# Mask sums in runs of four pairs, and two tile slots instead of three for g

## What was changed

TOGETHER goes from eight runs of two pairs to four runs of four in each of the groups 2 to 7. Behind the rows' stage the mask sums have the raw slots 0 to 3 and g has slots 4 and 5, where each had three; the first two g tiles instead of three are loaded by SyncE in the rows' stage, and every later one is loaded behind to_hi of the pair two before it, instead of three.

```diff
-    TOGETHER = [2] * (PG // 2)
+    TOGETHER = [4] * (PG // 4)
+    RAWG = 2
...
-        return k % (RAW // 2)
+        return k % (RAW - RAWG)
...
-                t, i = ("g", p), RAW // 2 + p % (RAW // 2)
+                t, i = ("g", p), RAW - RAWG + p % RAWG
...
-                    for p in range(RAW // 2):
+                    for p in range(RAWG):
                         load_adj(sp, "g", p)
...
                     to_hi(p - 1)
-                    if p - 1 + RAW // 2 < NPAIR:
-                        load_adj(act, "g", p - 1 + RAW // 2)
+                    if p - 1 + RAWG < NPAIR:
+                        load_adj(act, "g", p - 1 + RAWG)
```

## The computation

```python
h = relu(layernorm(x))
type_sum = adj @ h                                   # the mask sum
attn_a = sigmoid(concat([type_sum, h], 1) @ Wa.T + ba)
attn_b = sigmoid(concat([type_sum, h], 1) @ Wb.T + bb)
hs = h @ W_sa
scores = (hs @ a_l)[:, None] + (hs @ a_r)[None, :]
e = where(adj != 0, exp(-leaky_relu(scores, 0.01)), 0)
x_a = (e / (e.sum(1, keepdims=True) + 1e-5)) @ hs
x_b = adj @ (h @ W_gcnb) + b_gcnb
out = x + sigmoid(attn_a * x_a + attn_b * x_b)
```

## Where the time went without the edit

| | before |
|---|---|
| median of 3 runs (lowest to highest) | 664.98 us (663.88 to 665.54) |
| the profiled execution: its time, its span | 665.55 us, 663.7 us |
| PE busy in the span | 642.5 us (97%) |
| DVE, ACT, POOL busy | 518.6 (78%), 396.1 (60%), 385.8 us (58%) |
| PE busy from 140 to 640 us | 498.50 of 500 us |
| DVE busy from 140 to 640 us | 388.25 of 500 us |
| busy share of the 16 DMA engines from 140 to 640 us | 0.68 |

### Profiler output for the unedited kernel

The page is one execution under the profiler, slowest core; times in us unless marked ns, Lnnn a source line. Parts: engine busy times, 40 slices in busy tenths (PEclk is TensorE's granted clock), DMA queues, the critical chain, the costliest instruction groups (busy, mean ns, idle before and its releaser), DMA issues.

```text
span 663.7 us, 9034 instructions
## 1 busy us (share of the span) xinstructions
PE 642.5 (97%) x3016; PEld 438.5 (66%) x3016; DVE 518.6 (78%) x927; ACT 396.1 (60%) x599; POOL 385.8 (58%) x203
## 2 busy tenths in 40 slices
PE   6979989999999999999999999999999999999996
PEld 3323666767677666667667677677666676766785
DVE  6798989677986786857777599897976888666694
ACT  5567856566664665545656477564854656554663
POOL 4556556474675546635465456975576447544494
PEclk9999989999999999999999999999999999999999
DMA  9997836675577757866587655965587666876340
GB/s 328 405 403 270 333 123 207 228 232 194 170 293 260 225 183 239 323 199 210 197 257 270 215 163 188 355 230 174 186 307 268 198 212 216 261 243 193 123 158 33
DMA packets 45838, 153.84 MB, mean 232 GB/s; under 512 B 6240, under 2 KB 6880, under 8 KB 45792
## 3 DMA queue, kind: packets, MB, share of 16 engines
q1 hardware_dynamic: 23472, 82.20, 36.0%
q10 hardware_dynamic: 22320, 71.07, 31.9%
HBM read 149.03 MB, written 4.21 MB: 231 GB/s over the span
## 4 chain that ended last, share of the span: by engine, by line
PE 90%; DVE 5%; POOL 2%; DMA 2%; ACT 1%; issue 1%; ACTq 0%; DVEq 0%; POOLq 0%
PE attn_ps L824 17%; PE attn_ps L826 17%; PE attn_ps L825 17%; PE conv_ps L807 14%; PE conv_ps L808 14%; PE post_ps L850 2%; PE post_ps L852 2%; PE post_ps L851 2%; DVE junk L607 2%; DMA xin<-in_x 2%; DVE stats L590 1%; PE post_ps L894 1%; PE attn_ps L807 1%; DVE x_lo L613 1%; PE attn_ps L808 1%
## 5 line engine op out<-in xcount | busy, mean ns | idle before, releaser
L388 POOL TENSOR_TENSOR esum<-esum,g_all 128x1024 f32<-128x1024 f32 x120 | 296.1, 2468 | 230.6 <-DVE g_lo L650 228.7
L650 DVE TENSOR_TENSOR g_lo<-g_all,g_hi 128x1024 fp32r<-128x1024 f32 x128 | 204.5, 1598 | 72.0 <-ACT g_hi L471 71.6
L471 ACT ACTIVATE g_hi<-g_all 128x1024 fp32r<-128x1024 f32 x128 | 135.1, 1056 | 154.6 <-PE attn_ps L826 152.6
L824 PE MATMUL attn_ps<-g_hi,x_hi 128*128 128x512 f32 x508 | 204.5, 403 | 3.3 <-DVE g_lo L650 1.8
L826 PE MATMUL attn_ps<-g_lo,x_hi 128*128 128x512 f32 x508 | 198.9, 392 | 0.0
L825 PE MATMUL attn_ps<-g_hi,x_lo 128*128 128x512 f32 x508 | 198.6, 391 | 0.0
L640 DVE SCALAR_TENSOR_TENSOR g_all<-e_ps,cap,raw 128x512 f32<-128x512 f32 x256 | 179.0, 740 | 11.2 <-ACT e_ps L464 10.7
L464 ACT ACTIVATE e_ps<-lbc,nr 128x512 f32<-128x512 f32 x256 | 166.7, 680 | 28.0 <-DVE g_all L640 17.8
L807 PE MATMUL conv_ps<-raw,xh 128*128 128x512 bf16 x424 | 164.8, 389 | 0.0
L808 PE MATMUL conv_ps<-raw,xl 128*128 128x512 bf16 x424 | 164.1, 387 | 0.0
L824 PEld LDWEIGHTS attn_ps<-g_hi,x_hi 128*128 128x128 f32 x508 | 95.7, 188 | 24.5 <-DVE g_lo L650 2.3
(11 more groups left out here) (93 smaller groups left out, 505.0 us busy)
## 6 DMA issues: line engine op xcount, KB each, us to landing
raw<-in_adjt ACTq DMA_DIRECT2D x125, 512.0 KB, 4.1
raw<-in_adjt SPq DMA_DIRECT2D x120, 512.0 KB, 4.6
raw_more<-in_adjt SPq DMA_DIRECT2D x11, 512.0 KB, 11.7
xres<-in_x SPq DMA_DIRECT2D x8, 512.0 KB, 6.5
out<-xres SPq DMA_DIRECT2D x7, 512.0 KB, 3.1
xin<-in_x ACTq DMA_DIRECT2D x12, 256.0 KB, 6.4
xg<-in_x SPq DMA_DIRECT2D x6, 512.0 KB, 7.0
lbc<-l_scratch ACTq DMA_DIRECT2D x8, 256.0 KB, 5.3
```

The lines of the kernel that those rows point to most:

```text
L388: pool.tensor_tensor(s, s, src, ALU.add).then_inc(esum_done, 1)
L471: act.activation(g_hi[:, p % RH, :, :], g_all[:, p % RG, :, :], ACT.Copy).then_inc(ghi_done, 1)
L650: dve.tensor_tensor(g_lo[:, p % RH, :, :], g_all[:, p % RG, :, :], g_hi[:, p % RH, :, :].bitcast(F32), ALU.subtract).then_inc(glo_done, 1)
L824: pe.matmul(attn_ps[:, f, :], x_hi[:, j, cols], hi, start=(j == 0), stop=False)
```

## A guess before measuring

TensorE was taken to bound the kernel; 2 to 3 us lost at the start and 1 to 3 us in later long gaps, less perhaps 1 us of present waits, gave 668 us, range 663 to 676.

## Measured

Run time went up by 2.2%.

The changed kernel takes 678.94 us (median of 4, 677.30 to 682.58) against 665.26 us of the kernel before beside it: ratio 1.0221, 95% interval 1.0197 to 1.0245, 13.7 us slower. The profiled execution took 682.58 us, the longest of the four, with a span of 680.7 us.

A forecast was written before the change was run, and what follows sets the result against it.

The forecast's parts named there:

- the cost of a change-over: On TensorE, going from attention to a mask sum costs nothing: matmul starts stay 0.23 us apart.
- no gain from fewer runs: Behind the rows' stage, 24 fewer runs of mask sums remove no TensorE time; at most 3.3 us of waits could go.
- the smaller cushion: VectorE needs 3.1 us a pair against attention's 2.8 us; it catches up only in mask-sum blocks, now 7.3 us each.
- present waits: TensorE's waits behind the rows' stage, 1.8 us for g_lo and 1.5 us for s_lo; perhaps 1 us goes.
- The chain: From the end of attention p-4, g_hi, load, two g_all and g_lo take 8.2 us against 8.3 us until attention p.
- Loads in long gaps meet no mask-sum loads and may land sooner, which keeps this small: In long attention stretches, g loads may land sooner, keeping the later gaps' loss small, at 1 to 3 us.
- the start: Worst place: nine attention pairs before the first mask-sum block, third tile no longer loaded ahead; 2 to 3 us lost.
- the gaps of eight and nine pairs: Later stretches of eight and nine attention pairs between mask-sum blocks: 1 to 3 us lost over all of them.
- The 3.1 us of VectorE for a pair: VectorE's work for an attention pair: two g_all at 0.74 us and one g_lo at 1.60 us.

## Review

### Why the prediction missed the size

The prediction said 668 us; the kernel took 678.94 us, 13.7 us more than the kernel before. The main cause: with two tile slots for g, and each load queued behind the g_hi of an earlier pair, which itself waits for attention, tiles of g arrive late. VectorE waits 50.9 us for them instead of 0.3, and TensorE's waits for VectorE grow from 3.5 to 15.5 us. With a third slot for g put back and the runs of four kept, the kernel took 669.4 us instead of 678.9, 9.5 us less, and the waits for tiles were 2.4 us. With only the load issued ahead of g_hi, and two slots, it took 672.2 us, 6.7 us less. The runs of four make a late tile dearer: with two slots and runs of two VectorE waited 61.2 us for tiles, and the kernel took 669.7 us. That runs of four leave VectorE too long without mask sums, in which it could catch up, fits this, but no run shows that step by itself. The 4.7 us above the kernel before that are left with three slots go with the runs of four; 2.6 of them went when VectorE's dots were cut short (666.8 us). The kernel with three slots also has the gate rows and the bias replaced by other rows, and what that does to the time by itself was not measured.

- **The direction was right, and so was the cost of a change-over.** The prediction had TensorE as the bound, no gain from fewer runs, and new waits from the smaller cushion. The step from attention to a mask sum is as free after as before (attention at 412.85, mask sum at 413.08 us). Of the present waits, of which it let perhaps 1 us go, none went: 1.9, 1.5 and 0.2 us are still there.
- **The chain had the right links and the wrong margin.** The prediction summed the way from one attention pair to g_lo of the pair four later (g_hi 1.06, load 4.1, two g_all 1.48, g_lo 1.60: 8.2 us against 8.3 us allowed). The load does not wait for g_hi to end: it left at 193.16 us, and g_hi had started at 193.14. So by medians the chain is 7.2 us and has 1.1 us over, not 0.1, and the load itself may take 5.2 us. But the sum rested on the median landing. In the changed kernel the median is 3.4 us and the longest 9.9; the load of 193.16 us was used 10.0 us later.
- **The failed step: "Loads in long gaps meet no mask-sum loads and may land sooner, which keeps this small."** By it late tiles behind the start were worth part of 1 to 3 us, in the gaps of eight and nine pairs alone. Mostly the mask-sum loads do leave during a run, as slots come free. But SyncE works in order, and behind a wait for the group's final sum it held back the next run's loads and let out a store, new rows and four mask-sum tiles together, from 191.64 to 195.5 us. The g load of 193.16 us met them, in a gap of six pairs. DMA share was 1.03 and 414 GB/s from 200 to 206 us. The Trainium skill (Trainium Kernel Development and Optimization, Key Constraints) says that DMAs issued from the SP, ACT and POOL queues run on the same 16 engines and interleave; the trace agrees, with a g tile of ScalarE's queue used 10.0 us after its issue beside SyncE's six transfers. With the store moved behind the mask-sum loads this wait of 3.0 us went, and the kernel took 675.6 us, 3.3 us less; 46.0 us of VectorE's waits for tiles stayed, so the burst is a part of the cause and the two slots are the main one.
- **Half of the loss lay where the prediction put nothing.** In the profiled execution the start lost 3.0 us, near the 2 to 3 us predicted. The later gaps of eight and nine pairs lost 5.6 us (1 to 3 us predicted). Gaps of at most six pairs lost 8.0 us, of which the prediction had none; 1.7 us of these are a lower clock behind one wait. The start was not the worst place, as it had been called: the gap of six pairs between the runs at 23 and 29 lost 4.8 us.
- **VectorE's pace in the long gaps was mis-sized.** The 3.1 us of VectorE for a pair was the sum without dots and outputs; a pair that holds them took 4.65 us against 2.8 us of attention. With three slots, when hardly a tile was late, the gaps of eight pairs (63 to 71) and nine pairs (79 to 88) still cost 1.9 us each.
- **The parts make each other dearer.** The prediction added its costs place by place. Two slots with runs of two cost 5.1 us (669.7 us), runs of four with three slots 4.7 us, both 13.7 us, 3.9 us more than the sum. Each of these has an interval of some 1.7 us to either side.

### What to carry to other kernels

How far ahead a load is issued counts in time, not in slots: ask what the load is queued behind and how late the slowest landing is, not the median. A chain that closes by medians with about 1 us over can wait for every slow load. When the bound engine alternates two kinds of work, longer runs of each can make a tile slot worth more: here taking the third slot from g cost 5.1 us with runs of two, and giving it back saved 9.5 us with runs of four. Where there is no room for a slot more, issue the load as soon as the buffer's last reader is done, ahead of instructions that wait for something else: that alone gave back 6.7 of 13.7 us here.

### What the runs showed of the hardware

After TensorE had stood idle for 3.03 us, up to 206.37 us, its granted clock was 0.68 from 206 to 208 us, 0.50 from 208 to 210 and 0.97 from 210 to 212; 0.50 is the level of 1.2 GHz. In units of full speed that is (0.32 + 0.50 + 0.03) x 2 = 1.7 us on top of the wait, so that one late tile cost about 5 us in the profiled execution. It need not have cost that in the others: the mean granted clock of the profiled execution, the longest, was 0.990, and that of the three others 0.996 to 0.999.

Shorter waits were followed by a lower clock too, but not always. The wait of 1.9 us at the sixth attention pair, which is in the kernel before as well, was followed by it in both kernels (0.83 from 95 to 105 us in the changed one, 0.75 and 0.50 from 94 to 96 and from 96 to 98 us in the one before), but not in the profiles with runs of two, with the store moved, or with three slots and short dots, where the wait is as long. With two slots and short dots a wait of 1.80 us, up to 424.55 us, was followed by 0.78, 0.50 and 0.86 in three stretches of 2 us, again 1.7 us. The waits of 0.5 to 1.6 us in the changed kernel, at 371 to 489 us, were followed by no lower clock in the stretches read (1.00 from 420 to 440 us, for one).
